# Segment one-hots 80 columns wide and node work spread over three slots per chunk in a graph network on one core

## The edit

The one-hots of the usual order get 80 columns (WF) in place of 128 (WN = 128 stays for the general order), and with them the products, the window that is added, the stored tiles and the bound at which the flag turns to the general order. The node work takes three slots per chunk (GAP 3) and begins at slot 49 (HOOKS = 68 - 21 + 2), so that IN_SLOTS falls from 54 to 48.

```diff
--- before.py
+++ after.py
@@ -21,7 +21,7 @@
     E, CH = edge_attr.shape
     NT = -(-N // P)
     NP = NT * P
-    WN = P
+    WN, WF = P, 80
     NWIN = NP // WN
     TPG = 4
     GE = TPG * P
@@ -74,13 +74,13 @@
 
 
     EARLY = 4
-    GAP = 2
-    HOOKS = NS - GAP * NCH + 1
+    GAP = 3
+    HOOKS = NS - GAP * NCH + 2
     IN_SLOTS = HOOKS - 1
     PARTS = 3
     CA, CC = 7, 8
 
-    kept = nc.dram_tensor("kept_onehots", (NG - KEEP, P, TPG * WN), f32, kind="Internal").ap()
+    kept = nc.dram_tensor("kept_onehots", (NG - KEEP, P, TPG * WF), f32, kind="Internal").ap()
     table = [nc.dram_tensor(f"table{i}", (NP, F), f32, kind="Internal").ap() for i in range(NPH)]
 
     ctx = ExitStack()
@@ -132,7 +132,9 @@
 
 
         later = dst_abs[:, :].rearrange("p (v j n) -> p v j n", v=2, j=TPG)
-        onehot = [onehot2[:, 0, :, :], onehot2[:, 1, :, :], later[:, 0, :, :], later[:, 1, :, :]]
+        onehot = [a[:, v, :, :].rearrange("p j n -> p (j n)")[:, 0:TPG * WF].rearrange("p (j n) -> p j n", j=TPG)
+                  for a in (onehot2, later) for v in range(2)]
+        wide_onehot = onehot2[:, 0, :, :]
         rel_w = sb("rel_w", [P, TPG])
 
         fm = sb("fm", [P, 2, CN])
@@ -219,7 +221,6 @@
 
         B = [bank(f"bank{i}") for i in range(8)]
         ps_t, ps_h, ps_e, ps_z, ps_s, ps_u = B[:6]
-        ps_d = ps_s[:, WN:2 * WN]
         ps_run, ps_perm = ps_u[:, 0:NT], ps_u[:, 64:64 + 2 * NT].rearrange("p (a t) -> p a t", a=2)
 
         tile_banks = (B[1], B[2], B[3], B[5], B[0])
@@ -614,7 +615,7 @@
             nc.gpsimd.iota(past_due[:, :, 0:NCH - 1], pattern=[[P, HALVES], [-BR * U, NCH - 1]], base=1 + LAG - NODE_ROUND * U, channel_multiplier=1,
                            allow_small_or_imprecise_dtypes=True).then_inc(s["consts"], 1)
             nc.gpsimd.memset(eps_c[:, :], EPS).then_inc(s["consts"], 1)
-            nc.gpsimd.iota(short_of[:, :], pattern=[[W[0] - W[1], NB]], base=WN - W[0], channel_multiplier=0,
+            nc.gpsimd.iota(short_of[:, :], pattern=[[W[0] - W[1], NB]], base=WF - W[0], channel_multiplier=0,
                            allow_small_or_imprecise_dtypes=True).then_inc(s["consts"], 1)
             nc.gpsimd.iota(iota10[:, :, :], pattern=[[1, P + 1], [0, KB]], base=0, channel_multiplier=0,
                            allow_small_or_imprecise_dtypes=True).then_inc(s["build_consts"], 1)
@@ -1061,16 +1062,17 @@
                     data = rows[:, v, :, :]
 
                 def window(oh, signal):
+                    n = oh.shape[2]
                     if ph == 0:
                         for j in range(TPG):
 
                             half = oh[:, j, :].bitcast(bf16).rearrange("p (n t) -> p t n", t=2)[:, 1, :]
-                            nc.tensor.matmul(ps_d, ones16[:, :], half, start=(j == 0), stop=(j == TPG - 1))
+                            nc.tensor.matmul(ps_s[:, n:2 * n], ones16[:, :], half, start=(j == 0), stop=(j == TPG - 1))
                     for j in range(TPG):
-                        last = nc.tensor.matmul(ps_s[:, 0:WN], data[:, j, :], oh[:, j, :], start=(j == 0), stop=(j == TPG - 1))
+                        last = nc.tensor.matmul(ps_s[:, 0:n], data[:, j, :], oh[:, j, :], start=(j == 0), stop=(j == TPG - 1))
                     last.then_inc(signal, 1)
                 if general:
-                    oh = onehot[0]
+                    oh = wide_onehot
                     with pe.Fori(0, NWIN - 1) as w:
                         pe.wait_ge(s["gen_oh"], seq * NWIN + w + 1)
                         window(oh, s["gen_seg"])
@@ -1358,7 +1360,7 @@
             nc.vector.tensor_scalar(lo_i[:, :], listed, 127, None, ALU.bitwise_and).then_inc(s["list_bits"], 1)
             dve.wait_ge(s["prep"], 1)
 
-            link(nc.vector.tensor_scalar(base[:, :], lo[:, :], float(NP - WN), None, ALU.min))
+            link(nc.vector.tensor_scalar(base[:, :], lo[:, :], float(NP - WF), None, ALU.min))
             link(nc.vector.tensor_tensor(over[:, :], hi[:, :], base[:, :], ALU.subtract))
 
             dve.wait_ge(s["consts"], 9)
@@ -1366,7 +1368,7 @@
             link(nc.vector.tensor_scalar(past_due[:, :, 0:NCH - 1], past_due[:, :, 0:NCH - 1], 0.0, float(CN), ALU.is_gt, ALU.mult))
             project(0, 4, 0, 2)
             link(nc.vector.tensor_reduce(due[:, :], past_due[:, :, :], AX.X, ALU.add))
-            link(nc.vector.scalar_tensor_tensor(out=late[:, :], in0=due[:, :], scalar=float(WN - 1), in1=lo[:, :],
+            link(nc.vector.scalar_tensor_tensor(out=late[:, :], in0=due[:, :], scalar=float(WF - 1), in1=lo[:, :],
                                                 op0=ALU.add, op1=ALU.subtract))
             link(nc.vector.tensor_tensor(over[:, :], over[:, :], late[:, :], ALU.max))
             nc.vector.tensor_reduce(over1[:, :], over[:, :], AX.X, ALU.max)
@@ -1408,19 +1410,19 @@
             nc.vector.tensor_reduce(counts[0:16 * CA, :, :].rearrange("p a b -> p (a b)")[:, 0:NB * CC],
                                     cells[0:16 * CA, :, :, :].rearrange("p a b c -> p (a b) c")[:, 0:NB * CC, :], AX.X, ALU.add).then_inc(s["cells_done"], 1)
             nc.vector.tensor_tensor(span_hi[:, :], span_hi[:, :], short_of[:, :], ALU.add)
-            link(nc.vector.tensor_scalar(span_lo[:, :], span_lo[:, :], -float(WN), None, ALU.mult))
+            link(nc.vector.tensor_scalar(span_lo[:, :], span_lo[:, :], -float(WF), None, ALU.mult))
             link(nc.vector.tensor_reduce(over2[:, :], span_hi[:, :], AX.X, ALU.max))
             nc.vector.tensor_tensor(over2[:, :], over2[:, :], span_lo[:, :], ALU.max).then_inc(s["link"], 1)
             steps[0] += 1
             dve.wait_ge(s["summed"], 1)
             dve.wait_ge(s["link"], steps[0])
             link(nc.vector.tensor_reduce(most[0:CA, :], B[0][0:CA, 0:NB * CC], AX.X, ALU.max))
-            nc.vector.scalar_tensor_tensor(out=over2[0:CA, :], in0=most[0:CA, :], scalar=-1.0, in1=over2[0:CA, :],
+            nc.vector.scalar_tensor_tensor(out=over2[0:CA, :], in0=most[0:CA, :], scalar=float(WF - 1 - P), in1=over2[0:CA, :],
                                            op0=ALU.add, op1=ALU.max).then_inc(s["over2_done"], 1)
             dve.wait_ge(s["over2_turned"], 1)
             link(nc.vector.tensor_reduce(over_f2[:, :], B[0][0:1, P:2 * P], AX.X, ALU.max))
             link(nc.vector.tensor_tensor(over_f[:, :], over_f[:, :], over_f2[:, :], ALU.max))
-            nc.vector.tensor_scalar(flag[:, :], over_f[:, :], float(WN), None, ALU.is_ge).then_inc(s["lists_ready"], 1)
+            nc.vector.tensor_scalar(flag[:, :], over_f[:, :], float(WF), None, ALU.is_ge).then_inc(s["lists_ready"], 1)
             for h in range(HALVES):
                 to, frm = (a[:, h * P * TPG:(h + 1) * P * TPG].rearrange("p (q j) -> p q j", j=TPG) for a in (dst_rel, dst_abs))
                 for j in range(TPG):
@@ -1438,27 +1440,27 @@
 
             dve.wait_ge(s["zeroed"], 1)
 
-            def one_hots(seq, cols_ap, v, signal):
+            def one_hots(to, cols_ap, signal):
                 for j in range(TPG):
-                    last = nc.vector.tensor_scalar(onehot[v][:, j, :], iota[:, :], cols_ap(j), None, ALU.is_equal)
+                    last = nc.vector.tensor_scalar(to[:, j, :], iota[:, 0:to.shape[2]], cols_ap(j), None, ALU.is_equal)
                 last.then_inc(signal, 1)
 
             def fast_one_hots(l, v, kept_too):
 
                 wait(dve, s["seg_done"], l - U + 1)
                 wait(dve, oh_out[v], 16 * kept_too)
-                one_hots(None, lambda j: dst_rel[:, bass.ds(l * TPG + j, 1)], v, s["oh_done"])
+                one_hots(onehot[v], lambda j: dst_rel[:, bass.ds(l * TPG + j, 1)], s["oh_done"])
 
             def fast_add(ph, l):
                 seq = done_before(ph, False) + l
-                at = dve.value_load(base_row[0:1, bass.ds(l + first_of(ph, False), 1)], min_val=0, max_val=NP - WN)
+                at = dve.value_load(base_row[0:1, bass.ds(l + first_of(ph, False), 1)], min_val=0, max_val=NP - WF)
                 dve.wait_ge(s["seg_done"], seq + 1)
                 wait(dve, s["acc_done"], seq)
                 if ph == 0:
-                    o = sums[:, :, bass.ds(at, WN)]
-                    new = ps_s[:, 0:2 * WN].rearrange("p (a n) -> p a n", a=2)
+                    o = sums[:, :, bass.ds(at, WF)]
+                    new = ps_s[:, 0:2 * WF].rearrange("p (a n) -> p a n", a=2)
                 else:
-                    o, new = acc_a[:, bass.ds(at, WN)], ps_s[:, 0:WN]
+                    o, new = acc_a[:, bass.ds(at, WF)], ps_s[:, 0:WF]
                 nc.vector.tensor_tensor(o, o, new, ALU.add).then_inc(s["acc_done"], 1)
 
 
@@ -1555,11 +1557,11 @@
                     nc.vector.tensor_scalar(rel_w[:, :], dst_abs[:, bass.ds(g * TPG, TPG)], win_base[:, bass.ds(w, 1)], None,
                                             ALU.subtract).then_inc(s["gen_rel"], 1)
                     dve.wait_ge(s["gen_rel"], seq * NWIN + w + 1)
```

(4 more changed lines are left out.)

## The computation

```python
def _L0_gnn_ref(x, edge_index, edge_attr, timestamps, We1, be1, We2, be2, Wt, bt, Wn1, bn1, Wn2, bn2):
    ts = timestamps[:, None]
    ef = jax.nn.relu(edge_attr @ We1 + be1) @ We2 + be2
    tw = jax.nn.sigmoid(ts @ Wt + bt)
    ef = ef * tw
    row, col = (edge_index[0], edge_index[1])
    combined = jnp.concatenate([x[row], ef], axis=1)
    msg = jax.nn.relu(combined @ Wn1 + bn1) @ Wn2 + bn2
    out = jax.ops.segment_sum(msg, col, num_segments=x.shape[0])
    return out + x

def _L1_gnn_ref(x, edge_index, W_rel0, b_rel0, W_root0, W_rel1, b_rel1, W_root1):
...
    for i, (Wr, br, Wo) in enumerate(layers):
        msgs = x[src]
        agg = jax.ops.segment_sum(msgs, dst, num_segments=n) * inv_deg[:, None]
        x = agg @ Wr + br + x @ Wo
        if i != num_layers - 1:
            x = jax.nn.relu(x)
    return x

x = _layernorm(x + _L0_gnn_ref(x, edge_index, edge_attr_64, edge_weight, ...), axis=-1)
x = _layernorm(x + _L1_gnn_ref(x, edge_index, ...), axis=-1)
```

## Where the time went without the edit

| | before |
|---|---|
| median of 3 runs (lowest to highest) | 1886.36 us (1886.04 to 1888.36) |
| profiled execution: its own time, span | 1887.81 us, 1886.1 us |
| granted TensorE clock, mean of the span | 0.973 |
| PE busy | 1711.2 us (91%) |
| weight loads (PEld) busy | 1351.6 us (72%) |
| VectorE (DVE) busy | 1461.6 us (77%) |
| GpSimd (POOL) busy | 1355.2 us (72%) |
| ScalarE (ACT) busy | 947.1 us (50%) |
| indirect gathers (L655) | 1328, 1329.9 us, 1001 ns each |

### Profiler output for the unedited kernel

How to read it: one execution, slowest core, us unless ns; L and a number is a source line. 1 busy time by engine, 2 the same in 40 slices (tenths; PEclk the granted TensorE clock), 3 DMA queues, 4 the chain that set the end, 5 groups by cost and what they waited for, 6 DMA issues and landing times.

```text
span 1886.1 us, 40274 instructions
## 1 busy us (share of the span) xinstructions
PE 1711.2 (91%) x12057; PEld 1351.6 (72%) x12057; DVE 1461.6 (77%) x4431; ACT 947.1 (50%) x1676; POOL 1355.2 (72%) x1361
## 2 busy tenths in 40 slices
PE   5799999999999989888989799999998799999975
PEld 5578877777777777777778666677777576677765
DVE  6888877777777778777877777778999777779835
ACT  1355555555555556566657645454433444554412
POOL 5677777777777777777777477777776677777771
PEclk8799999999999999999999899999999899999988
DMA  6444545444454456566557433333335333334463
GB/s 161 136 131 136 138 136 129 130 132 127 129 135 128 130 161 186 164 181 186 173 170 201 138 87 94 95 100 95 109 109 168 100 96 99 100 96 110 109 173 110
DMA packets 183511, 249.17 MB, mean 132 GB/s; under 512 B 32701, under 2 KB 109458, under 8 KB 183322
## 3 DMA queue, kind: packets, MB, share of 16 engines
q1 hardware_dynamic: 140826, 159.95, 29.3%
q0 software_dynamic: 42496, 87.12, 17.8%
HBM read 214.18 MB, written 32.76 MB: 131 GB/s over the span
## 4 chain that ended last, share of the span: by engine, by line
PE 47%; POOL 19%; DVE 17%; issue 12%; DVEq 3%; ACT 1%; DMA 1%; SPq 0%; ACTq 0%
POOL rows L655 19%; PE bank L1276 17%; PE bank L1070 8%; PE bank L1261 6%; PE bank L1116 3%; PE bank L1110 3%; PE bank L1103 3%; DVE OD L1511 2%; DVE OS L1505 2%; PE bank L1024 2%; DVEq L1454 1%; DVE efT L1601 1%; DVE rank L1488 1%; PE bank L1095 1%; DVE sums L1462 1%
## 5 line engine op out<-in xcount | busy, mean ns | idle before, releaser
L655 POOL DMA_INDIRECT rows<-table,src_idx x1328 | 1329.9, 1001 | 477.8 <-issue 387.8
L904 ACT CAST abuf<-bank 128x444 bf16<-128x444 f32 (+3 forms) x686 | 306.2, 534 | 327.6 <-PE bank L1261 323.0
L1276 PE MATMUL bank<-abuf,x 128*128 128x444 bf16 (+3 forms) x1372 | 365.1, 348 | 0.0
L734 ACT ACTIVATE msg<-msg 128x512 f32<-128x512 f32 x196 | 123.8, 632 | 404.5 <-DVE msg L1594 404.2
L1511 DVE TENSOR_SCALAR OD<-iota_w,perm_dst 128x68 f16<-128x68 f16 (+15 forms) x1568 | 303.4, 282 | 0.0
L1116 PEld LDWEIGHTS bank<-wn,efT 128*128 128x128 f32 x1568 | 208.2, 193 | 95.1 <-issue 94.7
L741 ACT ACTIVATE tw<-tsb,cols 128x512 f32<-128x512 f32 x196 | 258.3, 1318 | 0.1
L1505 DVE TENSOR_TENSOR OS<-iota,perm_lo 128x1024 f16<-128x1024 f16 x216 | 198.5, 947 | 71.2 <-PE bank L1261 70.6
L1594 DVE TENSOR_TENSOR msg<-bank,rows 128x512 f32<-128x512 f32 x196 | 134.6, 687 | 143.9 <-PE bank L1116 97.1
L1276 PE MATMUL bank<-abuf,x3l 128*128 128x444 bf16 (+3 forms) x686 | 238.3, 347 | 0.0
L1110 PE MATMUL bank<-h,we 128*128 128x512 f32 x392 | 205.5, 606 | 31.0 <-DVE efT L1601 30.0
(11 more groups left out here) (175 smaller groups left out, 2427.8 us busy)
## 6 DMA issues: line engine op xcount, KB each, us to landing
tsb<-in_edge_weight SPq DMA_DIRECT2D x196, 256.0 KB
ea<-in_edge_attr SPq DMA_DIRECT2D x196, 128.0 KB
rows<-table,src_idx POOLq DMA_INDIRECT x1328
onehot<-kept_onehots SPq DMA_DIRECT2D x68, 256.0 KB, 2.8
dst_abs<-kept_onehots SPq DMA_DIRECT2D x68, 256.0 KB
kept_onehots<-onehot SPq DMA_DIRECT2D x38, 256.0 KB
kept_onehots<-dst_abs SPq DMA_DIRECT2D x38, 256.0 KB
table<-done_rows SPq DMA_DIRECT2D x19, 448.0 KB, 3.9
```

The costliest lines, as they stand in the source:

```text
L655: nc.gpsimd.indirect_dma_start(rows[:, u, j, :], None, table[ph][:, :], bass.IndirectOffsetOnAxis(ap=src_idx[:, g * TPG + j:g * TPG + j + ...
L904: last = nc.scalar.copy(abuf[:, n % 2, k, 0:WIDTH[p]], tile_banks[k][:, 0:WIDTH[p]])
L1276: last = nc.tensor.matmul(B[6 + p % 2][:, 0:WIDTH[p]], x3[:, t, part, :] if part < 2 else x3l[:, t, :], abuf[:, n % 2, k, 0:WIDTH[p]], sta ...
```

## Measured

The kernel now needs 0.65% more time.

| | before | changed |
|---|---|---|
| median (lowest to highest), us | 1886.04 (1885.19 to 1888.36) | 1898.12 (1896.17 to 1901.84) |
| span of the profiled execution | 1886.1 us | 1896.1 us |
| granted TensorE clock, mean | 0.973 | 0.964 |
| message stage, up to the first gather of phase 1 | 1076.9 us | 1061.7 us |
| phase 1, first gather to first gather of phase 2 | 395.3 us | 414.9 us |

The changed kernel is slower: ratio 1.0065, 95% interval 1.0051 to 1.0079. The stages of the two profiles add up to the 10 us between the spans: -15.2, +19.6 and +5.7 us.

A forecast was written before the change was run, and what follows sets the result against it. The prediction took GpSimd's gathers to bound the message stage and the stretch behind the units, with TensorE and gathers nearly level in the unit slots. Terms +12 - 3 - 3 = +6 us gave 1892 us, range 1866 to 1906.

The forecast's parts named there:

- Main cause: Later phases: units in 48 slots end 12 us earlier, but GpSimd, only four slots ahead, still has 16 slots of gathers.
- Behind the units: After the last unit of a later phase: 16 slots of gathers, 81 us, and about 4 us to the last sum.
- The unit stretch: Slots carrying dense units end 12 us earlier: 5 us from narrower one-hots, 7 us from six segment sums moved out.
- Phase 1: First later phase: 1388 + 85 = 1473 us against 1460.6 us before, 12 us later.
- Phase 2: Second later phase: three slots per chunk remove the node-work lag; 1781 + 85 = 1866 against 1869 us, 3 us earlier.
- The message stage: While messages are made: narrower one-hots save work off GpSimd's path, allowed 3 us of gain.
- The strongest counter-case: Unit stretch: segment sums fall in proportion to columns, 0.42 us per slot, 20 us per stretch; near 1862 us; faster 0.33.

## Looking back

### Why the prediction was right, and where its terms were off

The forecast was 1892 us (1866 to 1906), with slower as the likeliest outcome at 0.53; the kernel took 1898.1 us against 1886.0 us. The mechanism was right. That the total came as near is partly luck: in the profiles the message stage came out 12.2 us better than its term and the two later phases together 16.3 us worse.

**Main cause, right.** The kernel became slower because packing the 80 dense units into 48 slots in place of 54 makes each of these slots longer on TensorE, which was already full there, than its four gathers are on GpSimd. GpSimd fills its four row buffers, stops, and lacks that time behind the units, where it sets the pace. The gathers of the first 48 slots were held (kept waiting for a free buffer, beyond the usual 0.3 us between two gathers) for 30.0 us in phase 1 and 29.1 us in phase 2, against 4.6 and 3.3 us before, and those 192 gathers took 292.0 and 287.7 us in place of 265.5 and 263.3 us. With the schedule changed alone the kernel took 1910.9 us (+25.5). With eight row buffers in place of four, the changed kernel took 1873.5 us (-25), while the same buffers with the narrow one-hots and the old schedule moved 1873.6 us only to 1872.5 us.

**Behind the units, right in kind.** The prediction let GpSimd be only four slots ahead at the last unit, so that 16 slots of gathers and a few us remained, 85 us. In phase 1 the last unit ended at 1379.2 us and the last segment sum at 1467.0 us, 87.7 us later, against 60.7 us before; in phase 2 it was 88.7 us against 76.3 us. With every fourth gather left out in slots 52 to 67, phase 1 was 18.3 us shorter, close to the 20 us that were left out.

**The unit stretch, too large a gain.** The prediction let it end 12 us earlier: 5 us from the 80 columns (0.1 us per slot) and 7 us from the six segment sums that moved out. Measured from the phase's first gather, the last unit ended 5.4 us earlier in phase 1 (317.5 against 322.9 us) and 7.7 us earlier in phase 2 (313.1 against 320.8 us). The columns gave 0.04 us per slot: from the start of a segment sum to the next work on TensorE the unit stretch has 0.89 us at 128 columns and 0.85 us at 80 (medians), 2 us in 48 slots. Six segment sums at 0.89 us are 5.3 us, not 7, since the 1.13 us of the prediction is the length of a sum that stands alone. With the schedule changed alone the stretch ended 3.2 and 5.9 us earlier. Its end is VectorE's: the chain of the last 33 us (38 us before) goes over the masks of the last units, with VectorE busy for 99% of it, and packing takes no mask away. What that costs was not measured by itself.

In the message stage four products took 1.10 us at 128 columns and 1.09 us at 80. The timeline of the message stage, before and then changed (start us, us, engine, line; eight entries are four products):

```profile
603.84 0.97 PEld L1070 LDWEIGHTS bank<-dst_abs,msg 128*128 128x128 f32 x8
603.90 1.10 PE L1070 MATMUL bank<-dst_abs,msg 128*128 128x128 f32 x8
```

```profile
604.68 0.97 PEld L1072 LDWEIGHTS bank<-dst_abs,msg 128*128 128x128 f32 x8
604.71 1.09 PE L1072 MATMUL bank<-dst_abs,msg 128*128 128x80 f32 x8
```

The eight weight loads take 0.97 us in both: the feature rows are the stationary operand, and every product has its own. That the loads are the floor fits these times; no run changed them, so it is not shown. The Trainium skill, page "TensorE: Matmul & The Clock Gate", section "LDWEIGHTS (loading the stationary operand)", says that a load costs its columns divided by 1.2 in ns, which is 107 ns for 128 columns; from it I estimate 8 x 107 = 0.86 us for eight loads. The trace agrees: the eight entries occupied TensorE for 0.85 us in the unit stretch of the changed kernel.

**Phase 1, too small.** Forecast +12 us, measured +19.6 us. The unit stretch gained 6.6 us less than forecast, and the stretch behind it was 2.7 us longer than the 85 us, so that the last segment sum ended 21.7 us later after the phase's first gather (405.3 against 383.6 us). From there to the first gather of phase 2 it took 2 us less than before, which the prediction had not counted.

**Phase 2, wrong sign.** Forecast -3 us, measured +5.7 us. The last segment sum was to come earlier because three slots per chunk end the node work's hold on the slots. They nearly do: before, the last segment sum ended 22 us behind the last gather, and now 8 us. But with the units packed and only two slots per chunk the phase took 421.1 us, just 1.6 us more than with three (the medians of the two kernels, 1911.3 and 1898.1 us, are further apart than their phases). The sign turned on sizes: the last unit ended 7.7 us earlier and not 12, and 88.7 us passed behind it and not 85. So the last segment sum ended 401.8 us after the phase's first gather against 397.1 us before, 4.7 us later, and the work behind it took 1 us more.

**The message stage, too small.** Forecast -3 us, measured -15.2 us in the profile; over all profiles the stage took 1025.3 and 1023.6 us from first gather to first gather with 128 columns and 1010.4 to 1016.7 us with 80, about 10 us less. The changed kernel's profile has the shortest message stage of the six profiles with the same code up to there (1061.7 us, the others 1065.8 to 1068.0), so about 5 us of its 15 look like the spread between executions. The prediction counted the narrow one-hots as off GpSimd's path here. In the changed kernel's trace the 784 gathers were stretched less (7.9 us in sum beyond 945 ns each, 13.2 before) and held less (7.1 us, 15.8 before), and the pause ahead of phase 1's first gather was 17.0 us against 18.0. VectorE's window add fell from 414 to 313 ns and its four compares from 0.87 to 0.77 us. Which of VectorE's, TensorE's or the transfers' shares did it was not separated. The narrow one-hots alone gave 1873.6 us, 12 us less than before, which is the whole value of that half of the change.

**The strongest counter-case** (segment sums in proportion to columns, 1862 us) does not hold: it needs 0.42 us less per segment sum, and the unit stretch shows 0.04 us less.

### What to carry to other kernels

When two engines are nearly balanced over a long stretch, moving work forward on one of them makes the other run against the depth of the buffers between them, and what it loses is paid behind the stretch, where it is alone. Before packing work, count how many steps ahead the feeding engine may be (here four slots of 5 us, which the 48 longer slots used up), and deepen the buffers with the same edit or leave the work spread. Here the two came out alike: 1873.5 us packed with eight buffers, 1873.6 us spread with four. Ask also which engine sets the end of the stretch that is packed; here it was VectorE. A narrower moving operand saved little (0.04 us of 0.89) where each product loaded its own four-byte weights of 128 columns.

### What the runs showed of the hardware beyond this

TensorE's granted clock fell with the packed schedule and four buffers. Busy time over the last 20 slots of phase 1 (stretch, its length, PE, PEld, DVE, ACT and POOL busy with their counts, granted clock, DMA share, GB/s), kernel before and then changed:

```profile
1342.46:1472.27 129.81, 112.45 (x916) 94.46 (x914) 121.02 (x272) 50.41 (x106) 87.03 (x81) 0.99 0.47 136
```

```profile
1353.71:1476.61 122.90, 94.56 (x708) 85.51 (x707) 93.04 (x159) 37.08 (x74) 85.28 (x80) 0.89 0.45 121
```

TensorE was busy for 87% of that stretch before and for 77% after, and the granted clock went from 0.99 to 0.89. In phase 2 from slot 48 on it was 0.91 before and 0.83 after. With eight buffers and the packed schedule, in the fastest execution, it was 0.99 and 0.96. Segment sums that occupied TensorE for 0.85 us in the unit stretch took about 2 us at places in the tail of phase 2, as some did before (2.05 us):

```profile
1865.77 2.00 PE bank L1072 x8
```

The granted clock over these 2.00 us was 0.50, the lower of its two levels, 1.2 GHz in place of 2.4, and over the 5.9 us just before, in which the chain waits for a gather's rows to land, TensorE was busy for 2.6 us. The next segment sum on the chain took 1.09 us at 0.98. How much of the phase's time this costs was not measured by itself.
